# A fused attention and FFN layer: the output product in plain float32 instead of high and low parts

## The edit

The attention result is copied from PSUM once, as plain float32 (o_cols), and the output weights are used as they were loaded (wo). The product of one head is one float32 matmul for each 128 queries in place of three float32r matmuls. ScalarE's copy of the attention result stays; VectorE's subtraction and the splitting of the output weights go. The weights now load straight into the tile that TensorE reads, so each load waits until the last product with the weights before is done, and its place in the order of the DMA queue moves (steps 2 and 6 of a pair).

```diff
-        wo_raw = sb("wo_raw", [P, 2, DIM])
-        wo_hi = sb("wo_hi", [P, 2, DIM], F32R)
-        wo_lo = sb("wo_lo", [P, 2, DIM], F32R)
+        wo = sb("wo", [P, 2, DIM])
...
-        o_hi = sb("o_hi", [P, 2, CHUNK], F32R)
-        o_lo = sb("o_lo", [P, 2, CHUNK], F32R)
+        o_cols = sb("o_cols", [P, 2, CHUNK])
...
             def load_wo(p, pw, h, first=False):
                 if not first:
-                    sp.wait_ge(wo_lo_ready[h], p)
-                    sp.wait_ge(wo_hi_ready[h], p)
-                sp.dma_start(wo_raw[:, h, :], d["w_out"][pw][:, h, :]).then_inc(wo_loaded[h], 16)
+                    sp.wait_ge(out_ready, (p - 1) * 8 + 4 * (h + 1))
+                sp.dma_start(wo[:, h, :], d["w_out"][pw][:, h, :]).then_inc(wo_loaded[h], 16)
...
-            def wo_low(p, h):
-
-                pool.wait_ge(wo_hi_ready[h], p + 1)
-                nc.gpsimd.tensor_tensor(wo_lo[:, h, :], wo_raw[:, h, :], wo_hi[:, h, :].bitcast(F32),
-                                        ALU.subtract).then_inc(wo_lo_ready[h], 1)
...
-            def wo_high(p, h, first=False):
-
-                act.wait_ge(wo_loaded[h], (p + 1) * 16)
-                if not first:
-                    act.wait_ge(out_ready, p * 8 - (4 if h == 0 else 0))
-                nc.scalar.activation(wo_hi[:, h, :], wo_raw[:, h, :], ACT.Copy).then_inc(wo_hi_ready[h], 1)
...
-            def high_out(c, slot):
+            def take_out(c, slot):
 
                 act.wait_ge(o_ready, c + 1)
-                nc.scalar.activation(as_queries(o_hi[:, slot, :]), as_quadrants(o_ps[:, 0:CHUNK]),
-                                     ACT.Copy).then_inc(o_hi_ready, 1)
+                nc.scalar.activation(as_queries(o_cols[:, slot, :]), as_quadrants(o_ps[:, 0:CHUNK]),
+                                     ACT.Copy).then_inc(o_taken, 1)
...
-            def low_out(c, slot):
-
-                dve.wait_ge(o_hi_ready, c + 1)
-                nc.vector.tensor_tensor(as_queries(o_lo[:, slot, :]), as_quadrants(o_ps[:, 0:CHUNK]),
-                                        as_queries(o_hi[:, slot, :].bitcast(F32)), ALU.subtract).then_inc(o_lo_ready, 1)
...
             def output(c, k, p, first):
 
                 head, slot = (k // 4) % 2, k % 2
-                pe.wait_ge(o_lo_ready, c + 1)
+                pe.wait_ge(o_taken, c + 1)
                 if not first:
                     pe.wait_ge(y_added, c)
                 if k % 4 == 0:
-                    pe.wait_ge(wo_lo_ready[head], p + 1)
+                    pe.wait_ge(wo_loaded[head], (p + 1) * 16)
                 for n in range(2):
                     rows = slice(n * P, (n + 1) * P)
-                    chain(w_ps[:, n * DIM:(n + 1) * DIM],
-                          ((o_hi[:, slot, rows], wo_hi[:, head, :]), (o_hi[:, slot, rows], wo_lo[:, head, :]),
-                           (o_lo[:, slot, rows], wo_hi[:, head, :])), out_ready if n == 1 else None)
+                    chain(w_ps[:, n * DIM:(n + 1) * DIM], ((o_cols[:, slot, rows], wo[:, head, :]),),
+                          out_ready if n == 1 else None)
```

More of the change, by code:

```diff
@@ L151, in layer @@
         wo_loaded = [sem(f"wo_loaded{i}") for i in range(2)]
-        wo_hi_ready = [sem(f"wo_hi{i}") for i in range(2)]
-        wo_lo_ready = [sem(f"wo_lo{i}") for i in range(2)]
         proj_ready = sem("proj_ready")
@@ L167, in layer @@
         o_ready = sem("o_ready")
-        o_hi_ready = sem("o_hi_ready")
-        o_lo_ready = sem("o_lo_ready")
+        o_taken = sem("o_taken")
         inv_ready = sem("inv_ready")
@@ L344, in _ @@
                 load_part(1, 1, part)
-            load_wo(1, 1, 0)
             def move_chunk(c, n, first):
@@ L380, in batch @@
                         load_part(p + 2, (j + 2) % PAIRS_PER_SEQ, "qk1")
[L381 to L384, removed]
+                    if k8 == 2 and n > 2:
+                        load_wo(p, j, 1)
+                    if k8 == 2 and n == 2 and not first:
+                        load_wo(p, 0, 1)
+                    if k8 == 6 and not (last and j == PAIRS_PER_SEQ - 1):
+                        load_wo(p + 1, (j + 1) % PAIRS_PER_SEQ, 0)
                     last_round = last and n // 16 == SEQ_ROUNDS - 1
@@ L495, in _ @@
             w_low(0, "qk1")
-            wo_low(0, 0)
             pool.wait_ge(const_loaded, 32)
@@ L510, in step @@
                     w_low(p + 1, "v")
-                if k8 == 3:
-                    wo_low(p, 1)
                 if k8 == 4 and more:
                     w_low(p + 1, "qk1")
-                if k8 == 6 and more:
-                    wo_low(p + 1, 0)
                 if k == 1:
@@ L608, in _ @@
             w_high(0, "qk1", True)
-            wo_high(0, 0, True)
             for (place, part, n), bank in zip(FIRST_GROUPS, FIRST_BANKS):
@@ L623, in step @@
                     w_high(p + 1, "v")
-                if k % 8 == 3:
-                    wo_high(p, 1, first)
                 if k % 8 == 4 and more:
                     w_high(p + 1, "qk1")
-                if k % 8 == 6 and more:
-                    wo_high(p + 1, 0)
                 if not (first and k < 2):
-                    high_out(c - 2, k % 2)
+                    take_out(c - 2, k % 2)
                 g = None if tail or (first and k == 0) else group_at(k - 1, 1, last)
@@ L836, in step @@
                     turn(i, k, 1, first)
-                if has_out:
-                    low_out(c - 2, k % 2)
                 if (k - 1, 1) == LN_SLOT:
@@ L968, in values @@
                 if not (first and k == 0):
-                    pe.wait_ge(o_lo_ready, c)
+                    pe.wait_ge(o_taken, c)
                 if k % 8 == 0:
```

## What the kernel has to compute

```python
xn = layernorm(x)
qkv = einsum('bsd,od->bso', xn, w_qkv)            # 16 heads of 128: q, k, v
q, k = rope(q), rope(k)
attn = softmax(einsum('bqhd,bkhd->bhqk', q, k) / sqrt(128))
out = einsum('bhqk,bkhd->bqhd', attn, v)          # (4, 1024, 16 * 128)
attention = einsum('bso,do->bsd', out, w_out)     # the product that is changed
ffn = gelu(xn @ mxfp4(up) + up_bias) @ mxfp4(down) + down_bias
result = x + attention + ffn
```

## Where the time went without the edit

| | before |
|---|---|
| time, median of 3 | 2652.19 us |
| the profiled execution: its own time, its span | 2650.27 us, 2648.5 us |
| TensorE matmul busy (PE) | 2489.9 us, 94% of the span |
| TensorE weight load busy (PEld) | 2157.4 us, 81% |
| VectorE busy (DVE) | 2047.9 us, 77% |
| ScalarE busy (ACT) | 1356.4 us, 51% |
| GpSimd busy (POOL) | 1836.1 us, 69% |
| mean granted TensorE clock | 0.979 of full speed |

### Its profile

The page is one execution under the profiler, slowest core; times in us unless marked ns, Lnnn a source line. Parts: engine busy times, 40 slices in busy tenths (PEclk is TensorE's granted clock), DMA queues, the critical chain, the costliest instruction groups (busy, mean ns, idle before and its releaser), DMA issues. The chain is left out here.

```text
span 2648.5 us, 42033 instructions
## 1 busy us (share of the span) xinstructions
PE 2489.9 (94%) x12656; PEld 2157.4 (81%) x12656; DVE 2047.9 (77%) x3209; ACT 1356.4 (51%) x2518; POOL 1836.1 (69%) x1480
## 2 busy tenths in 40 slices
PE   5999999999999999999999999999999999999799
PEld 4887878888787888878788887878888787887688
DVE  6868778786877878787787878778687877868676
ACT  5555545555554555555455555545555454554333
POOL 6677767867776776787677678767767876776221
PEclk9999999999999999999999999999999999999999
DMA  3555545545654554546555454546555454544642
GB/s 105 135 132 132 136 105 153 129 119 162 161 138 105 150 128 121 132 127 169 136 152 128 121 134 125 138 110 171 137 150 136 123 138 112 144 121 111 189 172 64
DMA packets 233732, 354.30 MB, mean 134 GB/s; under 512 B 37840, under 2 KB 95440, under 8 KB 233424
## 3 DMA queue, kind: packets, MB, share of 16 engines
q1 hardware_dynamic: 233680, 353.72, 51.5%
HBM read 66.26 MB, written 18.87 MB: 32 GB/s over the span
## 5 line engine op out<-in xcount | busy, mean ns | idle before, releaser
L907 PE MATMUL o_ps<-keys_first,v_rows 128*128 128x256 f32 x4096 | 950.9, 386 | 0.0
L582 ACT ACTIVATE probs<-s_ps,neg_max 128x1024 f32<-128x1024 f32 x512 | 571.2, 1116 | 664.2 <-DVE neg_max L680 658.2
L680 DVE TENSOR_REDUCE neg_max<-s_ps 128x1 f32<-128x1024 f32 x512 | 621.5, 1219 | 341.9 <-PE s_ps L907 341.5
L907 PEld LDWEIGHTS o_ps<-keys_first,v_rows 128*128 128x128 f32 x4096 | 782.9, 195 | 105.9
L907 PE MATMUL s_ps<-seq_parts 128*128 128x512 f32 x3072 | 828.6, 407 | 36.9 <-POOL seq_parts L467 25.4
L907 PEld LDWEIGHTS s_ps<-seq_parts 128*128 128x128 f32 x3072 | 575.0, 188 | 160.7 <-POOL seq_parts L467 31.4
L460 POOL TENSOR_TENSOR rope_a<-rope_a,cos 128x512 f32<-128x512 f32 x253 | 329.4, 1302 | 541.6 <-ACT rope_b L574 541.6
L690 DVE STREAM_TRANSPOSE turned_blocks<-probs 128x512 f32<-128x512 f32 x1024 | 637.3, 679 | 26.5 <-DVE mx_inv L778 9.9
L907 PE MATMUL slot_ps<-seq_parts,w_parts 128*128 128x512 f32 x1512 | 388.7, 392 | 1.5 <-ACT probs L574 1.5
L588 ACT ACTIVATE o_hi<-o_ps 128x256 fp32r<-128x256 f32 x256 | 98.5, 385 | 525.2 <-PE o_ps L907 525.2
L465 POOL TENSOR_TENSOR rope_a<-rope_a,rope_b 128x512 f32<-128x512 f32 x253 | 330.7, 1307 | 19.8
(11 more groups left out here) (109 smaller groups left out, 2159.2 us busy)
## 6 DMA issues: line engine op xcount, KB each, us to landing
keys_first<-turned_blocks SPq DMA_DIRECT2D x2048, 128.0 KB, 2.7
w_raw<-in_w_qkv SPq DMA_DIRECT2D x96, 256.0 KB, 3.2
seq_parts<-xnt_parts SPq DMA_DIRECT2D x14, 1024.0 KB, 7.9
wo_raw<-in_w_out SPq DMA_DIRECT2D x64, 128.0 KB, 2.5
y<-in_x SPq DMA_DIRECT2D x16, 256.0 KB, 3.2
ln_x<-in_x SPq DMA_DIRECT2D x16, 256.0 KB, 3.8
xnt_parts<-ln_hi SPq DMA_DIRECT2D x16, 256.0 KB, 3.3
xnt_parts<-ln_lo SPq DMA_DIRECT2D x16, 256.0 KB, 3.6
```

Source lines behind the costliest of these rows:

```text
L582: nc.scalar.activation(probs[:, k2 % 4, :], s_ps[k2 % 2][:, :], ACT.Exp, bias=neg_max[:, col:col + 1], accum_out=row_sum[:, col:col + 1]). ...
L680: nc.vector.tensor_reduce(neg_max[:, k2 % 16:k2 % 16 + 1], s_ps[k2 % 2][:, :], AXX, ALU.max, negate=True).then_inc(max_ready, 1)
L907: ins = nc.tensor.matmul(out, w, m, start=(n == 0), stop=(n == len(terms) - 1))
```

## A guess before measuring

TensorE was taken to bound the attention stage: 26 us for the product plus 32 for returns make 58, about 29 hidden in waits, 29 remaining on 2652, less a little for lighter engines: 2676 us, range 2655 to 2694.

## Timing with the edit

The edit cost 0.83% of the run time.

The changed kernel takes 2673.11 us, the median of four runs (2672.41 to 2675.22), against 2652.1 us before: 21 us slower, a ratio of 1.0083 with a 95% interval of 1.0071 to 1.0095. The profiled execution took 2673.25 us with a span of 2671.4 us, 22.9 us more than before.

What follows compares the result with a forecast made beforehand.

Steps and rivals of the forecast that it cites:

- TensorE bounds the attention stage: Attention stage: an undisturbed step of about 8.3 us is TensorE matmuls back to back; other engines show only where TensorE waits.
- the work taken from VectorE, ScalarE and GpSimd would count for next to nothing: Removed low parts and weight copies on VectorE, ScalarE and GpSimd: none of them ends a wait worth naming.
- 5 us off its sum: Slack of the lighter engines: a little taken off the sum, 2681 to 2676 us.
- the product costs 0.10 us more a chunk: Output product on TensorE: four float32 records at 0.82 us replace six matmuls at 0.72; 26 us over 256 chunks.
- each return from float32 to float32r: TensorE, float32r projection right behind the new float32 output product: 0.2 us each, 160 times, 32 us.
- the layernorm wait takes back 0.6 us in a round: TensorE's layernorm wait (86.5 us, 16 times): about 0.6 us extra work in the four steps ahead comes out of it.
- the wait for the rotated keys takes back 1.2 us of 1.7: TensorE's wait for the rotated keys: 1.2 us of each 1.7 us wait absorbs its extra work, counted 16 times.
- the waits would shorten through TensorE's later arrival and not through lighter engines: Layernorm and rotated-keys waits: TensorE's extra work ahead comes out of them, about 29 us hidden in all.
- the release is a fixed chain: End of the layernorm wait: VectorE finishes seemingly in lockstep with GpSimd's rotation, so TensorE's extra work shortens the wait.
- The rival that forecast about 2630 us: Layernorm waits: freed VectorE and GpSimd take 3 us from each of 16, the switch costs nothing; faster had chance 0.13.

## Afterwards

### Why the prediction was right in its sum, and which of its terms were not

The kernel got 21 us slower because the plain float32 output product holds TensorE, the engine that sets the pace, for 0.86 us a chunk in place of 0.71: 0.15 us in 256 chunks, 38 us, of which some 17 were hidden in waits. With the product alone changed and every split kept on the other engines the kernel took 2671.4 us; with the splits taken away and six float32r matmuls kept (on high parts alone, with one head's weights) it took 2650.0, against 2651.6 before.

- That TensorE bounds the attention stage and that the work taken from VectorE, ScalarE and GpSimd would count for next to nothing: right. They lost 97, 19 and 44 us of busy time, and taking that work away alone changed the time by a ratio of 0.9994 (0.9985 to 1.0004). The forecast still took 5 us off its sum for them (2681 to 2676 us); that run gave 1.6 us, not clear of noise.
- That the product costs 0.10 us more a chunk, from 16 float32 records of the values product in 3.27 us: too small. It is 0.15.
- That each return from float32 to float32r (a float32r group right behind a float32 one) costs 0.2 us, 32 us in all: this step failed. There is no such price. This error and the one on the product have one source, the start of a record. Close views of the timeline of TensorE show it, two after and one before, each the end of a float32 group and the first float32r records behind it:

```profile
1257.92 0.59 PE L870 MATMUL w_ps<-wo,o_cols 128*128 128x256 f32 x2
1258.16 0.47 PE L870 MATMUL slot_ps<-w_parts,seq_parts 128*128 128x256 f32 x1
```

```profile
1258.13 0.38 PE L870 MATMUL w_ps<-wo,o_cols 128*128 128x256 f32 x1
1258.16 0.59 PE L870 MATMUL slot_ps<-w_parts,seq_parts 128*128 128x256 f32 x2
```

```profile
1287.70 0.59 PE L907 MATMUL o_ps<-keys_first,v_rows 128*128 128x256 f32 x2
1287.95 0.58 PE L907 MATMUL s_ps<-seq_parts 128*128 128x512 f32 x1
```

  The last two float32 records start 0.21 us apart (1257.92 and 1258.13), and the float32r record is put only 0.03 us behind the start of the last: from the start of these two to the float32r record it is 0.24 us, where two float32 records need 0.43. The record then lasts 0.47 us in place of 0.28, or 0.58 in place of 0.39, which is just the 0.19 us that the last float32 record still needs. So a float32 group looks 0.19 us too short, and what follows it looks 0.19 us too long: the distance from its start to the next group's, by which both prices were read, is less than it costs. 3.27 us is 15 spacings of 0.2155 us and one of 0.03, not 16 of 0.204, and the "0.2 us for the return" was the missing part of the last record. Counting it as a price for 160 returns (155 in the trace) put 58 us where 38 were due. With the output product of the changed kernel moved behind the projection in bank 1, next to the values product, the steps that lost such a return kept their length: 9.79, 9.88 and 9.95 us in the mean by kind of step, against 9.83, 9.86 and 9.95. That order took 2662.1 us, 11 less than the changed kernel; these 11 us are not in the steps that lost a return, and the same move in the kernel before gained nothing (2653.8 us, against 2652.5); their cause stays open.
- That the layernorm wait takes back 0.6 us in a round: right in size, 8.8 us in 16 rounds, 0.55 each. That the wait for the rotated keys takes back 1.2 us of 1.7: about twice too much. It took 8.5 us in 15 waits, 0.57 each, which is close to four chunks of 0.15 us; four chunks of 0.10 and four returns of 0.2 would be the 1.2. The forecast also counted 16 of these waits where the trace has 15, which makes its sum about 28 and not 29 us. The cost and the amount hidden were overstated together, 58 and 29 in place of 38 and 17, and another 5 us were taken off for the lighter engines, so the difference came out near the measured one by luck.
- That the waits would shorten through TensorE's later arrival and not through lighter engines: right. TensorE's wait for the layernorm was 86.5 us before; with the product changed and all splits kept it was 77.3, with the splits gone and six float32r matmuls kept 87.2. That the release is a fixed chain holds only for small shifts: with the product made twice, 3.45 us of extra work ahead of each wait took off only 2.3.
- Not in the sum at all: the values product behind the layernorm wait, which runs partly at the lower clock (0.63 granted in one such stretch) and grew from 4.75 to 5.17 us in the mean, 6.8 us in all.
- The rival that forecast about 2630 us, from freed engines that finish the layernorm rows earlier, didn't come about: those rows end with GpSimd's rotation, 0.15 us apart, and no wait shrank when the engines alone were relieved.

In the traces a float32 record of 256 columns takes 215 ns and a float32r matmul of 256 columns 119 (six in 0.71 us). The Trainium skill, "FP8 and Floating Point Precision", section "TensorE Precision Notes", gives true float32 four passes through the array. The Trainium skill, "TensorE: Matmul & The Clock Gate", section "Back-to-back issue gap", gives an isolated matmul of N columns a gap of N / 2.4 + 2.5 ns at 2.4 GHz. As an estimate from both, a record of two passes over 256 columns takes 215.8 ns, and the trace agrees with 215. For one pass the formula gives 109 ns, and the 119 measured for float32r decide. If a float32r matmul is one such pass, eight passes stand in place of six, and they cost 0.86 us in place of 0.71, a fifth more and not a third.

### What to carry to other kernels

Price a plain float32 matmul from two float32 groups that stand next to each other, not from a group that is followed by another type: there the following record starts early, and its extra length belongs to the group ahead of it. Replacing three float32r matmuls by one float32 matmul costs TensorE 0.86 us against 0.71 here, so by these two times it can pay only where the engines that make the parts set the pace. Look at which engine that is before counting what the others save: 160 us of busy time went from three engines here without moving the end.

### What the runs showed that was not expected

A longer product can buy back clock, though less than it costs. Behind TensorE's wait of 5.0 us for the layernorm the values product ran partly at the lower clock, 5.2 us in the mean; with the product made twice the wait was 2.6 us, and the values product took 3.27 us in 14 of 16 rounds, at a granted clock of 1.00 in the round that was read. So some 30 us (16 times 1.9) come on top of the waits in the changed kernel, and the doubled product got 28 of them back, while the kernel took 126 us more.

The length of the wait alone does not set the slow stretch. In the changed kernel it took about 5.1, 5.6, 5.8 and 4.2 us over and over, after waits that are equal within 0.05 us. In the kernel before it took 5.6, 4.7 and 4.2 over and over, and with the product alone changed the four lengths came back. With the product made twice, two waits of 2.6 us were followed by 4.32 and 4.22 us. So the 6.8 us that the stretch grew by hang on the place in such a pattern too; what sets the pattern is not shown.
